# The mixer's convolution passes on VectorE, split by taps and placed between the reads of the second and third chunk's rows

**Profiler page.** The page is one execution under the profiler, slowest core; times in us unless marked ns, Lnnn a source line. Parts: engine busy times, 40 slices in busy tenths (PEclk is TensorE's granted clock), DMA queues, the critical chain, the costliest instruction groups (busy, mean ns, idle before and its releaser), DMA issues. The chain is left out here.

```text
span 2864.6 us, 54829 instructions
## 1 busy us (share of the span) xinstructions
PE 2455.1 (86%) x16162; PEld 1364.4 (48%) x16162; DVE 2640.0 (92%) x6343; ACT 2072.3 (72%) x6299; POOL 2322.1 (81%) x2900
## 2 busy tenths in 40 slices
PE   5888888888888888888888888888888879588878
PEld 3444444544444444444444444444444445355544
DVE  7999999999999999999999999999999937577747
ACT  3788888888888888888888888888888736333325
POOL 5899999999999999999999999999999936344425
PEclk8899999999999999999999999999999979677769
DMA  4444444444444444444444444444444300000001
GB/s 128 118 122 118 118 119 121 124 123 118 120 124 118 123 120 118 119 125 125 119 118 122 118 123 120 123 119 124 121 125 118 100 15 1 1 1 1 1 1 30
DMA packets 367800, 279.65 MB, mean 98 GB/s; under 512 B 27590, under 2 KB 366608, under 8 KB 367504
## 3 DMA queue, kind: packets, MB, share of 16 engines
q1 hardware_dynamic: 366576, 274.06, 33.8%
q10 hardware_dynamic: 928, 2.10, 0.3%
HBM read 139.48 MB, written 136.58 MB: 96 GB/s over the span
## 5 line engine op out<-in xcount | busy, mean ns | idle before, releaser
L969 DVE MAX8 top<-work 128x8 f32<-128x512 f32 x1536 | 978.3, 678 | 0.0
L978 DVE MATCH_REPLACE8 work<-top,work 128x512 f32<-128x512 f32 x1024 | 684.4, 676 | 0.0
L1055 POOL TENSOR_TENSOR scores<-scores,cut 128x512 f32<-128x512 f32 x512 | 643.3, 1278 | 0.0
L588 PE MATMUL bank<-probs_t,u 128*64 128x512 f32 x2048 | 470.9, 602 | 11.5 <-ACT u L824 1.8
L1047 POOL TENSOR_SCALAR cut<-scores,minus_max_and_least 128x512 f32<-128x512 f32 x512 | 355.7, 695 | 46.9
L876 ACT ACTIVATE probs_of_tile<-scores,minus_max_and_least 128x512 f32<-128x512 f32 x512 | 376.4, 765 | 16.1 <-POOL scores L1055 16.0
L1068 POOL TENSOR_SCALAR probs_of_tile<-probs_of_tile,inverse 128x512 f32<-128x512 f32 x512 | 350.7, 696 | 26.9 <-DVE inverse L935 1.4
L978 DVE MATCH_REPLACE8 work<-top,scores 128x512 f32<-128x512 f32 x512 | 342.1, 676 | 0.0
L966 DVE MAX8 top<-scores 128x8 f32<-128x512 f32 x512 | 324.9, 676 | 1.1 <-ACT scores L817 1.0
L1051 POOL TENSOR_SCALAR cut<-cut 128x512 f32<-128x512 f32 x512 | 306.6, 615 | 21.6
L795 ACT ACTIVATE band<-band 128x129 f32<-128x129 f32 x512 | 155.1, 304 | 215.2 <-DMA band<-probs_scratch 214.9
(11 more groups left out here) (281 smaller groups left out, 4753.4 us busy)
## 6 DMA issues: line engine op xcount, KB each, us to landing
probs_scratch<-probs_of_tile SPq DMA_DIRECT2D x256, 256.0 KB, 2.5
band<-probs_scratch SPq DMA_DIRECT2D x256, 256.0 KB, 3.1
rel_scratch<-rel SPq DMA_DIRECT2D x256, 254.0 KB, 3.0
relj<-rel_scratch SPq DMA_DIRECT2D x256, 128.0 KB, 2.3
relj<-rel_scratch SPq DMA_DIRECT2D x512, 64.0 KB, 2.4
stream<-in_L_attn_a_x SPq DMA_DIRECT2D x4, 512.0 KB, 8.8
out_stream<-stream SPq DMA_DIRECT2D x8, 256.0 KB, 2.3
wout_rows<-in_L_attn_a_Wout ACTq DMA_DIRECT2D x1, 512.0 KB, 11.8
```

The source lines that it names most:

```text
L588: last = nc.tensor.matmul(U[HEADS[h], lo:hi], lhs, pt[mpar][:, h, jt, lo:hi], start=(jt == 0 and lo == 0), stop=(jt == NT - 1 and step > 0))
L969: nc.vector.max(top[q][:, h, 8 * rnd:8 * rnd + 8], work[:, h, :]).then_inc(s.next_tops, 1)
L978: nc.vector.match_replace(out=work[:, h, :], in_to_replace=top[q][:, h, 8 * rnd:8 * rnd + 8], in_values=sc[Tc][:, h, :] if rnd == 0 else w ...
L1055: nc.gpsimd.tensor_tensor(sc[Tc][:, h, :], sc[Tc][:, h, :], cut[:, h, :], ALU.add).then_inc(s.masked, 1)
```

**Timings so far.**

| | us |
|---|---|
| time, median of three | 2870.75 |
| the profiled execution's own time | 2866.37 |
| its span | 2864.6 |
| VectorE busy in the span | 2640.0 (92%) |
| TensorE busy in the span | 2455.1 (86%) |
| one middle step of the mixer (2617 to 2654.5): TensorE busy | 33.80 |
| the same step: VectorE busy | 27.13 |
| the same step: GpSimd busy | 16.31 |
| the same step: mean granted TensorE clock, full speed 1 | 0.73 |

**Computes.**

```python
zxbcdt = jnp.einsum('bld,ed->ble', u, W_in)
z = zxbcdt[..., :half]; xBC = zxbcdt[..., half:half + CONV_DIM]; dt = ...
xBC_ncl = jax.lax.conv_general_dilated(xBC_ncl, conv_w, window_strides=(1,),
                                       padding=[(D_CONV - 1, 0)], feature_group_count=CONV_DIM, ...)
xBC = jax.nn.silu(xBC_ncl.transpose(0, 2, 1) + conv_b)      # D_CONV = 4 taps
y = _ssd(xh * dt[..., None], A * dt, Bm, Cm, CHUNK)         # decays, states, products
y = y + xh * Dskip[None, None, :, None]
y = jnp.concatenate([y, z], axis=-1)
y = (y - mu) / jnp.sqrt(var + 1e-05) * ln_w + ln_b
return jnp.einsum('ble,de->bld', y, W_out)
```

**Change tried.** The eight convolution passes are no longer in one piece ahead of `before(cur, 2)`. Taps 0 and 1 (four passes) stay there; the two passes of tap 2 stand between `before(cur, 2)` and `before(cur, 3)`; the two passes of tap 3 stand behind `before(cur, 3)`, ahead of `states(cur)`. The passes themselves, their operands and their semaphores are the same; the dictionary of the links between taps moves out of the function.

```diff
-            def convolution(j):
-
-                at = {}
-                for tap in range(CONV):
+            at = {}
+
+            def convolution(j, taps):
+
+                for tap in taps:
...
                 if front is not None:
-                    convolution(front)
+                    convolution(front, (0, 1))
                 if cur is not None:
                     before(cur, 2)
+                if front is not None:
+                    convolution(front, (2,))
+                if cur is not None:
                     before(cur, 3)
+                if front is not None:
+                    convolution(front, (3,))
+                if cur is not None:
                     states(cur)
```

**Effect.** Faster: a run takes 1.3% less time than it did.

The changed kernel takes 2835.3 us (median of four runs, 2831.83 to 2838.97); the kernel before took 2872.57 us beside it (2867.4 to 2877.15). The ratio is 0.9871, 95% interval 0.9849 to 0.9893: 37 us less. The prediction was 2839 us.

The account below looks back on a forecast made before the run. VectorE was to bind once TensorE's idle time went. Order 3.7 to 4.3 us a step, clock up to 2 to 3 more, about 1 off in some steps: likeliest 4.6 a step, 32 in all, 2839 us, range 2818 to 2857.

Parts of the forecast that it names:

- the third chunk's weights would be ready some 4.25 us earlier: VectorE, third chunk: two weight products fall under GpSimd's spreads, 4.8 us at most; weights ready near 2636 instead of 2640.25.
- the overlap, forecast as 0.8 us: VectorE, third chunk: some 0.8 us of bank reads now run during GpSimd's hold, an estimate.
- TensorE's 3.68 us would go, nearly all: TensorE, before turning the fourth chunk: its 3.68 us wait for VectorE's reads of the third chunk's bank nearly disappears.
- the order would give 3.7 to 4.3 us a step at one clock: Mixer steps with front and current batch: 3.7 to 4.3 us shorter each, clock as it is; 26 to 30 us in seven.
- less about 1 us in some steps for silu: Step's end: silu waits for the late last tap, a spread may precede its last pass; about 1 us off in some steps.
- the clock would give up to 2 to 3 us a step: TensorE: with idle time gone the granted clock may stay up longer, up to 2 to 3 us more a step, until VectorE binds.
- The prediction's way to a slower kernel: Low clock begins at one-column products anyway, lasts through dense ones; 2 us more a step, 2885 us; chance of slower 0.06.
- VectorE would bind then: Mixer step: a longer high clock shortens the step only until VectorE, with no fewer passes, becomes the limit.
- the prediction had counted 4.4: VectorE waits it could give up: 1.48 us for the variance and 2.93 us for the first chunk's bank.
- seven steps would gain alike, 4.6 us each: Mixer's seven steps with front and current batch: likeliest gain 4.6 us a step, 32 us in all.

**Why the prediction was right, and where it was off.**

The main cause: four of VectorE's eight convolution passes no longer stand ahead of the third chunk's reads and weights. So TensorE's wait of 3.68 us for these reads, ahead of turning the fourth chunk into the one bank, is gone in every late step of the mixer (counted from one centering of the back batch to the next), and TensorE's stretch at the lower clock is 10 us long there instead of 20. A late step went from 37.63 to 30.65 us. With the old order kept and only TensorE's wait filled with idle products, a late step took 33.91 us at nearly the same mean clock as the changed kernel's (0.85 and 0.83). By this comparison about 3.3 us of the 7.0 us are the order of the work at one clock, and about 3.7 us are the clock. This split is an estimate, and other rows put the order lower. Between steps with little low clock (0.95 and 0.94, both orders with idle products) the orders stand 2.5 us apart, and 0.9 us of that is a wait that the idle products brought into the old order. On TensorE itself the idle time of a late step fell by 2.0 us (3.70 to 1.66) and the busy time by 4.9 us (33.93 to 28.99).

- That the third chunk's weights would be ready some 4.25 us earlier: right. They are done 9.57 us after the centering instead of 13.90 us, 4.33 us earlier. The reads of the bank ran beside GpSimd's spread of the decays at 0.27 us each (0.28 us without one), and only the two weight products (3.90 us for both) waited. From the start of the third tap (before) or of the third chunk's reads (after) to the states VectorE needed 11.11 us before and needs 10.27 us now; the 0.84 us between them are the overlap, forecast as 0.8 us. The Trainium skill (GPSIMD Engine Reference, section 8, Key points) says that GpSimd shares its SBUF interfaces with VectorE and that VectorE's instructions with two SBUF inputs are among those that contend. The trace agrees: passes with two inputs in SBUF took 2.38 us beside a spread and 0.73 us without one, and reads of the bank took no longer beside one.
- That TensorE's 3.68 us would go, nearly all: right for this wait, but a new one of 1.58 us came, for the fourth chunk's weights. The prediction also named the bank as what TensorE stands for; the bank alone is not it. With the four reads taken ahead and the weights left behind, TensorE waited 3.61 us, one product later. For the wait to go, reads and weights both had to come early.
- That the order would give 3.7 to 4.3 us a step at one clock, less about 1 us in some steps for silu: 3.3 us by the first of the comparisons above, 2.5 us or less by the others, so rather too high. A spread of GpSimd did slip in ahead of silu, ahead of its second pass and not its last; that pass took 2.34 us instead of 0.68 us. A second collision was not foreseen: the first chunk's weights now meet a spread too, 2.51 us for both instead of 1.29. These two cost 2.9 us; less the 0.84 us won, VectorE's busy time rose by 2.0 us a step (27.34 to 29.36), with no pass more than before.
- That the clock would give up to 2 to 3 us a step: this term was too small. It gave 3.7 us in a late step by the first comparison. The prediction's way to a slower kernel had the low clock begin at the one-column products anyway and last through the dense ones. It did begin behind them, but it was back after 10 us instead of 20 us.
- That VectorE would bind then: right. It waits 0.9 us in a step, where it waited 9.8 us; and when idle products held the clock at a mean of 0.94, the step fell only to 30.17 us. Of the 9.8 us the prediction had counted 4.4; the largest wait, 5.4 us for the second chunk's bank, it did not name, and that went too.
- That seven steps would gain alike, 4.6 us each: not so. Of the seven, the first gained 0.4 us (it has 16 to 17 us at the lower clock in both kernels); four later steps gained 6.9 to 7.4 us, the two others 3.1 and 4.7 us. That the sum, 36.6 us against 32 us forecast, came out so close is in part luck: the steps with little gain and the order's term that was too large offset the clock term that was too small.

What isn't shown is what makes the clock come back early. With only the four reads taken ahead TensorE waited as long (3.61 us), just behind the turn of the fourth chunk, and the low stretch was 14 us in late steps and 21 us in an earlier one. The Trainium skill (TensorE: Matmul & The Clock Gate, What's actually happening) says that the clock is set by how busy TensorE has been. The kernel before agrees, as its clock fell at the end of the wait of 3.68 us (1.00 up to 2638 us, 0.52 from 2638 to 2642). With that wait filled but for 0.96 us the clock fell all the same, a little later, among one-column products and with TensorE busy 1.00 of 1.00 us in the profile, so that the busy time in these rows lets one forecast neither the fall nor the return.

**What to carry to other kernels.**

When one engine hands over several pieces of work in a step, look at what its long block stands in front of: independent passes can go behind the reads that free a bank and behind the products that the next engine waits for, piece by piece, but both of these have to come early, or the wait only moves on by one instruction. Place what reads PSUM under the other engine's hold of SBUF, as those reads ran beside it at full speed here (0.27 us each). On VectorE look too at what the moved work now meets: here two other operations came to run beside GpSimd's and cost 2.9 us a step more. On TensorE count a removed wait twice, by its own length and by the clock that it costs afterwards, and compare orders at equal granted clock before giving the gain to one of them.

**What the runs showed of the hardware.**

- TensorE stayed at the lower clock for long while the profile called it busy without a break. In one step of the kernel before, its wait ended at 2601.27 us, it was busy 3.98 to 4.00 us of every 4 us from 2602 us on, and the clock came back only in the last of these two windows:

```profile
2614.00:2618.00 4.00, 4.00 (x9) 1.77 (x8) 1.17 (x5) 1.50 (x3) 2.00 (x2) 0.50 0.00 0
2618.00:2622.00 4.00, 4.00 (x6) 0.94 (x6) 0.89 (x2) 0.76 (x2) 0.00 (x0) 0.61 0.00 0
```

- In the changed kernel with two idle products, the same instructions in the same order gave steps of two lengths in one execution, 34.70, 30.17, 34.70 and 30.17 us in turn, at a mean clock of 0.75 and 0.94: a stage like this can settle into a pattern that alternates.
- Idle products meant to keep the clock up cost time where it fell all the same: with five of them a step in the old order took 40.63 us (mean clock 0.75), 3 us more than without (37.63 us, 0.73).
